# Residual of a gated attention block moved from TensorE to GpSimd and VectorE, with two smaller moves at the start

### What does this kernel compute?

```python
# cut from the reference; attention: 16 heads of 8, rotary k and v; experts: 8, the best 2 per row
x = x + tanh(g_xattn) * (attention(layernorm(x), ctx, ctx) @ Wp.T + bp)
logits = layernorm(x) @ gate_kernel
w = softmax(top2(logits))
x = x + tanh(g_ffn) * sum_over_top2(w * ((silu(z @ w0) * (z @ w1)) @ wo))   # z = layernorm(x)
```

### What does the change do?

Three things move. The two transfers of the bias (a row broadcast and a column) are issued by ScalarE instead of SyncE. The scaling of `wo` goes from ScalarE, late in the attention part, to GpSimd, in its steps 2 to 9. The product with `idg` is left out: GpSimd adds input and scaled bias for two tiles at a time into a ring `xb`, VectorE adds that to the PSUM columns, and on TensorE only the 8 gate columns still have a product with the turned input. The input ring is now refilled only after GpSimd's sum has read it.

```diff
-        idg = sb("idg", [P, XW])
+        xb = sb("xb", [P, 8, D])
...
@@ sync
+                    wait_for(sp, xb_done, t + 1, back=4)
...
-                sp.dma_start(bp[:, :], A["L0_xattn_bp"].unsqueeze(0).broadcast_to([P, D])).then_inc(bpc_in, 16)
-                sp.dma_start(bpc[:, :], A["L0_xattn_bp"].unsqueeze(1)).then_inc(bpc_in, 16)
@@ tensor
-                            pe.wait_ge(logit_ready, 4)
+                            pe.wait_ge(logit_ready, 2)
...
-                        pe.matmul(psO[:, 368:368 + XW], xcT[:, t.buf(8), 0:P], idg[:, :], start=True, stop=False, skip_group_check=True)
-                        pe.matmul(psO[:, 368:368 + XW], oT[:, t.buf(2), :], wTg[:, :], start=False, stop=True, skip_group_check=True).then_inc(attn_ps, 1)
+                        pe.matmul(psO[:, 368:368 + XW], oT[:, t.buf(2), :], wTg[:, :], start=True, stop=False, skip_group_check=True)
+                        pe.matmul(psO[:, 368 + D:368 + XW], xcT[:, t.buf(8), 0:P], gatec[:, :], start=False, stop=True, skip_group_check=True).then_inc(attn_ps, 1)
@@ scalar
                 act.dma_start(wnat[:, 3, :], A["L0_xattn_Wp"]).then_inc(wp_in, 16)
+                act.dma_start(bp[:, :], A["L0_xattn_bp"].unsqueeze(0).broadcast_to([P, D])).then_inc(bpc_in, 16)
+                act.dma_start(bpc[:, :], A["L0_xattn_bp"].unsqueeze(1)).then_inc(bpc_in, 16)
...
-                    if s[0] is None and EARLY + 3 <= s[1] < EARLY + 3 + E:
-                        e = s[1] - (EARLY + 3)
-                        if e == 0:
-                            act.wait_ge(experts_in, 16 * (2 + E))
-                        nc.scalar.activation(wo[:, e, :, :], wo[:, e, :, :], ACT.Copy, scale=tg[:, 1:2]).then_inc(wo_ready, 1)
@@ vector
-                    nc.vector.tensor_copy(idg[:, 0:D], ident[:, :]).then_inc(logit_ready, 1)
-                    dve.wait_ge(gate_ready, 1)
-                    nc.vector.tensor_copy(idg[:, D:XW], gatec[:, :]).then_inc(logit_ready, 1)
...
-                        nc.vector.tensor_tensor(one(x1, t), psO[:, 368:368 + D], bpg[:, 0:D], ALU.add).then_inc(x1_done, 1)
+                        wait_for(dve, xb_done, t)
+                        nc.vector.tensor_tensor(one(x1, t), psO[:, 368:368 + D], xb[:, t.buf(8), :], ALU.add).then_inc(x1_done, 1)
@@ gpsimd, between the sum kvr and the powers of the step
+                    if s[0] is None and 2 <= s[1] < 2 + E:
+                        e = s[1] - 2
+                        if e == 0:
+                            pool.wait_ge(experts_in, 16 * (2 + E))
+                            pool.wait_ge(tanh_ready, 1)
+                        nc.gpsimd.tensor_scalar(wo[:, e, :, :], wo[:, e, :, :], tg[:, 1:2], None, ALU.mult).then_inc(wo_ready, 1)
...
+                    if (t := ATT_POOL.at(s, 5)) and t.buf(2):
+                        if t.turn is None and t.k == 1:
+                            pool.wait_ge(first_in, 32)
+                            pool.wait_ge(bias_ready, 1)
+                        rows_in(pool, t)
+                        wait_for(pool, x1_done, t, back=8)
+                        nc.gpsimd.tensor_tensor(xb[:, t.buf(8) - 1:t.buf(8) + 1, :], xring[:, t.buf(4) - 1:t.buf(4) + 1, :],
+                                                bpg[:, 0:D].unsqueeze(1).broadcast_to([P, 2, D]), ALU.add).then_inc(xb_done, 2)
```

More of the change, by code:

```diff
@@ L220, in flamingo_block @@
         pv_ps, rden_done, on_done = sem("pv_ps"), sem("rden_done"), sem("on_done")
-        oT_ps, oT_sb, attn_ps, x1_done, logit_done = sem("oT_ps"), sem("oT_sb"), sem("attn_ps"), sem("x1_done"), sem("logit_done")
+        xb_done, oT_ps, oT_sb, attn_ps, x1_done, logit_done = sem("xb_done"), sem("oT_ps"), sem("oT_sb"), sem("attn_ps"), sem("x1_done"), sem("logit_done")
         st2_done, mv2_done, wq_step, gate_ps, gate_ready, wo_ready = sem("st2_done"), sem("mv2_done"), sem("wq_step"), sem("gate_ps"), sem("gate_ready"), sem("wo_ready")
@@ L858, in logits @@
                     dve.wait_ge(bias_ready, 1)
-                    dve.wait_ge(logit_ready, 4)
+                    dve.wait_ge(logit_ready, 2)
                 def first_table(n):
```

### Where does the old version spend its time?

The page is one execution under the profiler, slowest core; times in us unless marked ns, Lnnn a source line. Parts: engine busy times, 40 slices in busy tenths (PEclk is TensorE's granted clock), DMA queues, the critical chain, the costliest instruction groups (busy, mean ns, idle before and its releaser), DMA issues.

```text
span 551.5 us, 21069 instructions
## 1 busy us (share of the span) xinstructions
PE 518.2 (94%) x6123; PEld 453.1 (82%) x6124; DVE 395.7 (72%) x1418; ACT 429.8 (78%) x1098; POOL 372.4 (68%) x516
## 2 busy tenths in 40 slices
PE   7999999999999999999999989999999999999850
PEld 6788888888888888888788768989889999999750
DVE  5789999999999999999899855484433333336664
ACT  2889999999999999999999866655556668777630
POOL 3225778777877877787686757777777777666560
PEclk9999999999999999999999999999999999999985
DMA  3731111121211112121121211334433333358977
GB/s 91 217 92 46 56 57 59 43 67 48 62 53 57 53 43 67 48 62 56 48 62 52 82 54 53 100 104 116 128 101 97 105 109 98 93 147 273 292 219 228
DMA packets 64241, 52.97 MB, mean 96 GB/s; under 512 B 8607, under 2 KB 60064, under 8 KB 64176
## 3 DMA queue, kind: packets, MB, share of 16 engines
q1 hardware_dynamic: 46848, 30.86, 19.9%
q0 software_dynamic: 8448, 16.93, 9.2%
q10 hardware_dynamic: 8880, 4.39, 2.7%
HBM read 29.44 MB, written 23.22 MB: 95 GB/s over the span
## 4 chain that ended last, share of the span: by engine, by line
PE 82%; DMA 5%; issue 4%; DVE 2%; ACT 1%; ACTq 1%; SPq 1%; POOL 1%; POOLq 0%; DVEq 0%
PE psH L605 18%; PE psK L585 12%; PE psH L485 7%; PE psK L621 5%; PE psG L500 5%; PE psH L491 5%; PE psH L500 5%; PE psK L473 5%; PE psO L621 4%; PE psX L466 3%; PE psO L519 3%; PE psO L520 3%; PE psO L478 2%; PE psO L543 1%; PE psX L530 1%
## 5 line engine op out<-in xcount | busy, mean ns | idle before, releaser
L1246 POOL DMA_INDIRECT results<-ys,zin x136 | 134.7, 990 | 54.4 <-issue 41.3
L1179 POOL DMA_INDIRECT lists<-zp,dest x128 | 127.9, 999 | 34.0 <-issue 27.8
L605 PE MATMUL psH<-zT,wcur 128*128 128x128 f32 (+1 forms) x760 | 131.1, 321 | 5.6 <-ACT wcur L762 2.3
L605 PEld LDWEIGHTS psH<-zT,wcur 128*128 128x128 f32 x760 | 109.4, 191 | 14.0 <-issue 4.4
L1082 DVE TENSOR_TENSOR hm<-psH,hs 128x512 f32<-128x512 f32 x68 | 47.0, 691 | 94.0 <-PE psH L605 52.9
L981 DVE TENSOR_REDUCE mx<-psH 128x8 fp32r<-128x512 f32 x128 | 82.5, 686 | 12.4 <-PE psH L485 11.0
L585 PEld LDWEIGHTS psK<-v,pT 128*64 128x64 f32 x2048 | 65.1, 138 | 25.7 <-issue 25.7
L696 ACT ACTIVATE ex<-psH,rs 128x512 f32<-128x512 f32 x128 | 83.9, 688 | 0.8 <-PE psH L491 0.4
L585 PE MATMUL psK<-v,pT 128*64 128x64 f32 x2048 | 73.8, 225 | 0.9 <-DVE ropA L1043 0.8
L762 ACT COPY wcur<-w 128x512 f32 x95 | 56.0, 616 | 23.9 <-issue 16.0
L747 ACT COPY v<-kvr 64x64 f32<-64x64 f32 x256 | 63.7, 249 | 2.2
(11 more groups left out here) (176 smaller groups left out, 1074.1 us busy)
## 6 DMA issues: line engine op xcount, KB each, us to landing
yy<-results SPq DMA_DIRECT2D x16, 512.0 KB, 5.0
zin<-lists SPq DMA_DIRECT2D x41, 130.0 KB
out_dram<-x ACTq DMA_DIRECT2D x16, 256.0 KB, 3.9
xring<-in_x_dram SPq DMA_DIRECT2D x31, 128.0 KB
cring<-in_ctx_dram SPq DMA_DIRECT2D x31, 128.0 KB
zin<-lists SPq DMA_DIRECT2D x54, 65.0 KB
results<-ys,zin POOLq DMA_INDIRECT x136, 2.6
w<-in_L_ffn_w_kernel_dram SPq DMA_DIRECT2D x2, 1024.0 KB, 7.3
```

What stands on the lines that cost most here:

```text
L605: last = pe.matmul(bank[t.buf(2)][:, k * ET + c.start:k * ET + c.stop], wcur[:, t.buf(2), h, a, k * P:(k + 1) * P], zT[:, t.buf(2), c], st ...
L1179: nc.gpsimd.indirect_dma_start(lists, bass.IndirectOffsetOnAxis(ap=dest[:, t.buf(4), j:j + 1], axis=0), zp[:, t.buf(4), j, :], None).then_ ...
L1246: nc.gpsimd.indirect_dma_start(results, bass.IndirectOffsetOnAxis(ap=zin[:, t.buf(8), h, D:D + 1].bitcast(U32), axis=0), ys[:, t.buf(8), h ...
```

### How fast was the old version?

| what | number |
|---|---|
| profiled execution, its own time / span | 553.66 us / 551.5 us |
| busy share of the span: PE, weight loads, DVE, ACT, POOL | 94%, 82%, 72%, 78%, 68% |
| granted TensorE clock, mean | 0.985 |
| chain that ended last, share by engine: PE, DMA, issue, DVE, ACT, POOL | 82%, 5%, 4%, 2%, 1%, 1% |
| chain, L519 (input times `idg`) and L520 (output times `wTg`) | 3% and 3% of the span |
| scaling of `wo` on ACT (L755) | 8 times, 492 ns each, starts from 255.6 to 290.6 us |
| transfers of `wo` (L368) | issued from 19.1 to 25.3 us, median 6.1 us to landing |

### Faster or slower?

Run time stayed within half a per cent, up by 0.31%.

The changed kernel took 554.24 us (median of 42 runs), the kernel before 552.51 us beside it (42 runs): ratio 1.0031, 95% interval 1.0018 to 1.0044. It is slower by 1.7 us. The two profiled executions stand the other way round (552.35 us after, 553.66 us before, spans 550.5 and 551.5 us): the one of before ran 1.1 us over its median and the one of after 1.9 us under.

The account below looks back on a forecast made before the run. TensorE was taken to set the attention part's pace. Gains of 5.1 + 0.7 + 1.5 made 7.3 us, less 1.3 for what nearly full engines don't return; forecast 546.0 us, range 541.5 to 551.0.

Parts of the forecast that it names:

- saving on TensorE: Attention part: streaming 8 columns instead of 136 cuts 0.22 us to 0.14, saving 0.08 us a tile, 5.1 over 64 tiles.
- GpSimd has room: Attention part: GpSimd, idle 1.15 us a tile, was expected to fit the new sum of 0.37 us a tile.
- The slower case that I named: Attention part: half of GpSimd's extra 0.37 us finds no idle time, some 12 us more, about 562 us; slower overall 0.09.
- The early scalings: Early attention part: some 1 us lost while GpSimd runs eight scalings of the output weights and the weights land.
- ScalarE without the scalings: Between 255 and 291 us: ScalarE loses eight scalings of 0.49 us that push it past the pace, gaining 1.5 us.
- The start: Kernel start: TensorE no longer waits for the bias column; the next product needs an earlier copy, gaining about 0.7 us.

### Why was the prediction wrong?

It said 546 us and faster; the measured change was from 552.5 to 554.2 us, slower by 0.31% (0.18 to 0.44).

**Main cause.** The change put a sum of input and bias (128x256, 0.73 us for every two tiles) into GpSimd's queue ahead of two scatters and of the small running counts that TensorE and ScalarE wait for once in four tiles. With the counts 0.7 us later, every fourth tile took 5.07 to 5.10 us instead of 4.83 to 4.90. With nothing but that sum moved to the end of GpSimd's step, every fourth tile took 4.81 to 4.88 us and the kernel 549.5 us, 0.5% under the kernel before (ratio 0.9948, interval 0.9925 to 0.9971, where the changed kernel has 1.0031). And the saving on TensorE that was to pay for it, forecast as 5.1 us, was not there: with the product narrowed alone, and the residual left out, the kernel took 2.1 us less. Up to the last tile's turned input the changed kernel lost 2.9 us: 0.6 gained at the start, 2.25 lost in one tile that took 7.09 us instead of 4.84, 1.5 lost in the 41 tiles behind it (the long fourth tiles, less 0.03 us gained in the common ones), 0.3 gained in the last ones. Moving the sum gave back 3.3 us there, 2.4 of it from tile 18 to tile 56, and 4.7 us in the time; where the other 1.4 us come from is open.

**The saving on TensorE, forecast as 0.08 us a tile and 5.1 us in all: the step that failed first.** I took the cost of an 8-column product from one pair of starts in the prologue, 10.27 and 10.41 us, 0.14 us apart, right after TensorE had idled for 2 us. The rows beside them already said otherwise: from the first load at 10.05 to the next product at 10.66 there are six weight loads, 0.10 us each:

```profile
10.05 0.30 PEld L535 LDWEIGHTS psG<-gatec,wnat 128*128 128x128 f32 x2 [2.15 <-issue]
10.27 0.30 PEld L536 LDWEIGHTS psG<-gatec,bpc 128*128 128x128 f32 x2
10.41 0.28 PEld L461 LDWEIGHTS psH<-ident 128*128 128x128 f32 x2
10.66 0.30 PEld L473 LDWEIGHTS psK<-wT,xcT 128*128 128x128 f32 x2
```

In the steady part the next load follows the 8-column product's after 0.226 us and followed the 136-column one's after 0.229 (means of 41 tiles, 100 to 300 us), so the product's own slot got 0.003 us shorter and not 0.08. Two runs with the residual left out show what that is worth: with the product narrowed and nothing else changed, the kernel took 550.7 us against 552.8, and a tile 4.78 us instead of 4.81; with the 8-column product run a second time, a tile took 5.00 us and the kernel 565.5. So a float32 product with 128 weight columns here costs its two weight loads, and up to 136 streamed columns come with them. It is not one price for any product: 32 loads with 64 weight columns take 1.01 us in the changed kernel's trace (L584 from 223.14), 0.03 us each. The Trainium skill, "TensorE: Matmul & The Clock Gate", section "LDWEIGHTS (loading the stationary operand)", gives a weight load as its columns divided by 1.2 in ns; an estimate from that is 107 ns for 128 columns and 213 ns for two loads. The trace roughly agrees, with the 226 ns above.

The 0.03 us that a tile did get shorter hardly come from the product's own slot. They go with results that come sooner: VectorE's first read of the finished columns begins a median of 0.32 us after that last product's start instead of 0.43 (for example 201.06 behind 200.74, and 203.36 behind 202.93). That link was not tested.

**GpSimd has room, I said, 1.15 us idle a tile for 0.37 us of work.** The room was there and the sum's length was right (0.73 us), but the mean doesn't say who waits for what stands behind it. GpSimd's rows stand in the order of its program, and the counts were done 0.76 us before TensorE took them up before the change; the new sum ate just that. The slower case that I named (half of the extra work finds no idle time) had the right engine and the wrong mechanism: the addition costs nothing in three tiles of four and 0.25 us in the fourth, not 0.18 us in each, and the kernel took 554 us, not 562.

**The early scalings, forecast as a loss of about 1 us.** The forecast gave the eight scalings of the output weights no price on GpSimd, and its sum left the 1 us out. They take GpSimd 0.93 us each, where ScalarE took 0.49, and pile up with the new sums and the first scatters: one tile took 7.09 us instead of 4.84. Two waits make up most of that: TensorE's weight loads were idle for 1.25 us until GpSimd's counts came, and for 0.78 us because a small sum on VectorE took 0.90 us instead of 0.17, ended just behind one of the scalings and held up the maximum that TensorE needed. The forecast had no such link between GpSimd and VectorE. With the scalings back on ScalarE and all else as changed it took 5.07 us, and the last tile came 1.6 us earlier, but the time, 553.4 us, is not told apart from that of the changed kernel.

**ScalarE without the scalings, forecast as 1.5 us.** The forecast gave no working for that figure. With the scalings on GpSimd the stretch from tile 52 to the last took 55.06 us, and 55.81 with nothing but them put back on ScalarE: 0.7 us, about half of the forecast. Tile 57 fell from 5.69 us before the change to 4.82, but tile 58 rose from 5.04 to 5.63: the next delay there took up most of it.

**The start, forecast as 0.7 us.** The third tile's input was turned 0.53 us earlier. But two kernels that don't move the bias were 0.35 us early as well; between the means of the three kernels without the move and the four with it lie 0.4 us.

**What both pieces cost together.** With the scalings back on ScalarE and the sum at the end of its step, the last tile's input was turned at 303.6 us (305.7 before the change, 308.6 with it) and the kernel took 549.9 us (ratio 0.9941, 0.9915 to 0.9968). That is about the narrow product's gain again, with the residual computed: with the residual left out the last input was turned at 303.9 us and the kernel took 550.7.

**What stays open.** The attention part ends 2.9 us later with the change, and the time is only 1.7 us longer. Some 0.4 us of the difference lie outside the profiled span: time less span is a median of 2.2 us for the kernel before and 1.8 for the changed one. In the profiled executions the lag of 3.4 us holds up to about 500 us and goes in the last expert tiles, from 503 to 528 us, where the kernel with the sum at the end of the step gains some 3 us on the kernel before as well; with one profile each that can't be told from the spread of the runs (551 to 559 us for the changed kernel).

### What carries over to other kernels?

Price a narrow matmul by the distance to the next instruction in a full stretch, not by its columns and not in a prologue: where each product loads its own 128 columns of float32 weights, cutting the streamed columns from 136 to 8 left the slot of the product as it was (0.229 and 0.226 us), and one more product of 8 columns cost 0.22 us a tile. Before work goes to an engine with idle time, look in its queue for what stands behind the new piece and how early that is now; idle time in the mean is no slack if a small result that others wait for comes right after. If the piece has no early reader, put it behind them. Look also at what VectorE does while the new piece runs: its small sums can stand still for that long.

### What did the hardware show unexpectedly?

GpSimd's scaling of 128x256 float32 by one number per row took a median of 933 ns, longer than its sum of two such tiles (732 to 737 ns); ScalarE does the scaling in 492 ns.

A small VectorE instruction stretched while GpSimd's new sum ran. Groups of VectorE, 100 to 250 us, first the changed kernel, then the one with the sum at the end of the step (busy us, mean ns, idle before):

```profile
L952 DVE SCALAR_TENSOR_TENSOR nmr<-mv,rs 128x2 f32<-128x2 f32 x15 | 6.7, 444 | 0.0
```

```profile
L952 DVE SCALAR_TENSOR_TENSOR nmr<-mv,rs 128x2 f32<-128x2 f32 x16 | 2.4, 151 | 0.0
```

It took 444 ns instead of 151, and in two places it ended within 0.05 us of GpSimd's sum (at 203.84 with the sum ending at 203.80, and at 252.63 with 252.60). Most of VectorE's larger instructions, which read PSUM or one tile, kept their length. The Trainium skill, "GPSIMD Engine Reference", section "Key points", says that GpSimd's access to SBUF is shared with VectorE and that VectorE instructions with two SBUF inputs contend for it; these rows agree. In the two tiles with these places it didn't set the time (4.81 and 4.78 us). In the tile of 7.09 us it did: there a sum of two halves of `oh` took 0.90 us instead of 0.17, up to the end of GpSimd's scaling, and TensorE's weight loads waited 0.78 us for the maximum behind it.
